# Cross attention with a mixture of experts: another order of events in the pipelined attention

### What is the reference?

```python
def _L0_xattn_ref(x, latents, ln_m_g, ln_m_b, ln_l_g, ln_l_b, Wq, Wkv, Wout):
    heads, dim_head = (16, 64)
    scale = dim_head ** (-0.5)
    x = layer_norm(x, ln_m_g, ln_m_b)
    lat = layer_norm(latents, ln_l_g, ln_l_b)
    q = lat @ Wq
    kv_input = jnp.concatenate([x, lat], axis=1)
    k, v = jnp.split(kv_input @ Wkv, 2, axis=-1)
    q, k, v = (split_heads(q), split_heads(k), split_heads(v))
    dots = jnp.einsum('bhid,bhjd->bhij', q, k) * scale
    attn = jax.nn.softmax(dots, axis=-1)
    out = jnp.einsum('bhij,bhjd->bhid', attn, v)
    out = out.transpose(0, 2, 1, 3).reshape(b, m, heads * dim_head)
    return out @ Wout
# x = x + xattn(context, layernorm(x)); then x = x + ffn(layernorm(x)), 32 experts, top 4
```

### Which lines change?

Only the order in the list is changed, and one event is cut in two. The high parts of q and k become events of their own, `hi`; those of q come in two lots, parts 0 and 1, then 2 and 3, which may stand at different places. In blocks 0 and 2 the projection of q moves between the first two maxima, its second lot behind the sixth score event. In project blocks k and q stand elsewhere among the maxima, and q is followed by the last values and the fourth maximum. `row` for head 1 moves next to `sum`, one score event earlier than `sum` was; `out` and the next block's `row` move too. What is computed is the same.

```diff
-        after = {(0, 0): [own("max", d, 1, 0)],
-                 (0, 5): [own("max", d, 1, 3)],
-                 (0, 8): [],
-                 (1, 0): [old("sum", prev)],
+        def project_q():
+            return [nxt("q", b, n % 2), nxt("hi", "q", b, n % 2, (0, 1))]
+        def project_k(i):
+            return [nxt("k", b, i), nxt("hi", "k", b, i, (0, 1))]
+        q_again, q_low = nxt("hi", "q", b, n % 2, (2, 3)), nxt("lo", "q", b, n % 2)
...
+        first_values = values(own, d, (0, 1, 2))
+        more_values = values(own, d, (3, 4, 5))
+        last_values = values(old, prev, (6, 7, 8))
...
+        after = {(0, 8): [own("row", d, 1), old("sum", prev)],
                  (1, 1): [],
-                 (1, 2): [nxt("max", n, 0, 0)],
-                 (1, 3): values(own, d, (0, 1, 2)) + [old("norm", prev), nxt("max", n, 0, 1)],
-                 (1, 5): [old("out", prev, 0), nxt("max", n, 0, 2)],
-                 (1, 6): [],
-                 (1, 7): [old("out", prev, 1), nxt("row", n, 0)],
-                 (1, 8): []}
-        tail_values = values(old, prev, (6, 7, 8))
+                 (1, 2): [next_max[0]],
+                 (1, 3): first_values + [old("norm", prev), next_max[1]]}
         if project:
-            after[0, 1] = [nxt("k", b, 0), own("max", d, 1, 1)]
-            after[0, 3] = [nxt("lo", "k", b, 0), nxt("k", b, 1), own("max", d, 1, 2)]
-            after[0, 4] = [nxt("lo", "k", b, 1)]
-            after[0, 5] += [nxt("k", b, 2), nxt("lo", "k", b, 2)] + tail_values
-            after[0, 5] += [nxt("q", b, 0), own("row", d, 1)]
-            after[0, 6] = [nxt("lo", "q", b, 0)]
-            after[1, 5] = [old("out", prev, 0), nxt("v", b, 0), nxt("max", n, 0, 2)]
-            after[1, 5] += values(own, d, (3, 4, 5)) + [nxt("v", b, 1), nxt("max", n, 0, 3)]
-            after[1, 6] = [nxt("v", b, 2)]
+            after[0, 0] = [own_max[0]] + project_k(0) + [own_max[1]]
+            after[0, 2] = project_k(1) + [k_low[0], own_max[2]]
+            after[0, 3] = [k_low[1]]
+            after[0, 4] = project_k(2) + [k_low[2]]
+            after[0, 5] = project_q() + [q_again] + last_values + [own_max[3], q_low]
+            after[1, 4] = [out[0], next_max[2]]
+            after[1, 5] = [nxt("v", b, 0), next_max[3]]
+            after[1, 6] = more_values + [nxt("row", n, 0), out[1]]
+            after[1, 7] = [nxt("v", b, 1)]
+            after[1, 8] = [nxt("v", b, 2)]
         else:
-            after[0, 2] = [own("max", d, 1, 1), nxt("q", b, 1), own("max", d, 1, 2)]
-            after[0, 5] += [nxt("lo", "q", b, 1)] + tail_values + [own("row", d, 1)]
-            after[1, 5] += values(own, d, (3, 4, 5)) + [nxt("max", n, 0, 3)]
+            after[0, 0] = [own_max[0]] + project_q() + [own_max[1]]
+            after[0, 3] = [own_max[2]]
+            after[0, 5] = [q_again] + last_values + [q_low, own_max[3]]
+            after[1, 4] = [out[0], next_max[2]]
+            after[1, 6] = [out[1], next_max[3]] + more_values + [nxt("row", n, 0)]
...
-                    if kind in "kq":
+                    if kind == "hi":
...
+                        for part in parts:
+                            h = part % 2
...
-                                for rows in (ROWK[h], OTHER[h]):
-                                    ins = act.activation(q1[h][rows, lo:lo + w], ps_t[jn % 2][ROWK[h], 0:w],
-                                                         ACT.Copy, scale=DH ** -0.5)
-                        ins.then_inc(pair_hi, 1)
+                                ins = act.activation(q1[h][(ROWK if part < 2 else OTHER)[h], lo:lo + w],
+                                                     ps_t[jn % 2][ROWK[h], 0:w], ACT.Copy, scale=DH ** -0.5)
+                        if parts[-1] == (1 if which == "k" else 3):
+                            ins.then_inc(pair_hi, 1)
```

More of the change, by code:

```diff
@@ new lines, in project_k @@
+        def project_k(i):
+            return [nxt("k", b, i), nxt("hi", "k", b, i, (0, 1))]
+        q_again, q_low = nxt("hi", "q", b, n % 2, (2, 3)), nxt("lo", "q", b, n % 2)
+        k_low = [nxt("lo", "k", b, i) for i in range(3)]
+        first_values = values(own, d, (0, 1, 2))
+        more_values = values(own, d, (3, 4, 5))
+        last_values = values(old, prev, (6, 7, 8))
+        own_max = [own("max", d, 1, i) for i in range(4)]
+        next_max = [nxt("max", n, 0, i) for i in range(4)]
@@ new lines, in attention_plan @@
+        out = [old("out", prev, i) for i in range(2)]
+        after = {(0, 8): [own("row", d, 1), old("sum", prev)],
+                 (1, 1): [],
+                 (1, 2): [next_max[0]],
+                 (1, 3): first_values + [old("norm", prev), next_max[1]]}
+        if project:
+            after[0, 0] = [own_max[0]] + project_k(0) + [own_max[1]]
[8 more added lines that the diff above has]
+            after[1, 8] = [nxt("v", b, 2)]
+        else:
+            after[0, 0] = [own_max[0]] + project_q() + [own_max[1]]
[3 more added lines that the diff above has]
+            after[1, 6] = [out[1], next_max[3]] + more_values + [nxt("row", n, 0)]
@@ L110, in attention_plan @@
                 turn += [own("st", d, h, kt)] + ([own("add", d, h, kt)] if kt else []) + after.get((h, kt), [])
[L112 to L117, removed]
+    before = [("w", 0)]
+    for i in range(3):
+        before += [("k", 0, i), ("hi", "k", 0, i, (0, 1)), ("lo", "k", 0, i)]
+    before += [("q", 0, 0), ("hi", "q", 0, 0, (0, 1)), ("hi", "q", 0, 0, (2, 3)), ("v", 0, 0), ("max", 0, 0, 0),
+               ("lo", "q", 0, 0), ("v", 0, 1), ("max", 0, 0, 1), ("v", 0, 2), ("max", 0, 0, 2), ("max", 0, 0, 3),
+               ("row", 0, 0)]
+    before = [(ev, -1) for ev in before]
+    assert sorted(map(str, before)) == sorted(str(item) for item in turn if item[1] == -1)
     def stand_in(ev, back):
@@ L1253, in attend @@
                         act.activation(w_hi[:, :, :, :], w_hp[:, :, 0:2, :], ACT.Copy).then_inc(w_hi_ready, 1)
-                    if kind in "kq":
-                        jn, more = own_job(ev, turn)
-                        lo, w = ((0, 512), (512, 512), (S, CT))[ev[2]]
+                    if kind == "hi":
+                        _, which, b, i, parts = ev
+                        jn, more = own_job((which, b, i), turn)
+                        lo, w = ((0, 512), (512, 512), (S, CT))[i]
                         job_filled(act, jn, more)
-                        for h in range(2):
-                            if kind == "k":
-                                ins = act.activation(k1[a][h][ROWK[h], lo:lo + w], ps_t[jn % 2][ROWK[h], 0:w], ACT.Copy)
-                            else:
-                                for rows in (ROWK[h], OTHER[h]):
-                                    ins = act.activation(q1[h][rows, lo:lo + w], ps_t[jn % 2][ROWK[h], 0:w],
-                                                         ACT.Copy, scale=DH ** -0.5)
-                        ins.then_inc(pair_hi, 1)
+                        for part in parts:
+                            h = part % 2
+                            if which == "k":
+                                ins = act.activation(k1[b][h][ROWK[h], lo:lo + w], ps_t[jn % 2][ROWK[h], 0:w], ACT.Copy)
+                            else:
+                                ins = act.activation(q1[h][(ROWK if part < 2 else OTHER)[h], lo:lo + w],
+                                                     ps_t[jn % 2][ROWK[h], 0:w], ACT.Copy, scale=DH ** -0.5)
+                        if parts[-1] == (1 if which == "k" else 3):
+                            ins.then_inc(pair_hi, 1)
                     if kind == "v":
```

### What did one profiled run look like?

One profiled execution on the slowest core, in us unless ns is written; L12 is line 12 of the kernel. 1 busy time (PEld: TensorE's weight loads), 2 busy tenths in 40 slices (PEclk: granted clock), 3 DMA queues, 4 the chain that ended last, 5 costly groups with the idle time before them and its releaser, 6 DMA issues.

```text
span 1885.0 us, 25548 instructions
## 1 busy us (share of the span) xinstructions
PE 1563.7 (83%) x7946; PEld 1099.8 (58%) x7946; DVE 1023.2 (54%) x1423; ACT 799.9 (42%) x1543; POOL 889.3 (47%) x775
## 2 busy tenths in 40 slices
PE   2798899898998998999899898649689999999800
PEld 2555555555555555555555555347589999999800
DVE  5455555556456456455555555474356666666533
ACT  2344444444434434444444443242256666666500
POOL 4356656656556566566565566416701101011175
PEclk8799999999999999999999999859889999999955
DMA  9000000000000000000000000102255455455236
GB/s 302 12 21 12 1 21 13 1 12 20 0 12 10 10 12 8 12 12 8 12 12 8 12 13 1 52 15 78 97 193 180 157 183 181 160 180 182 69 106 117
DMA packets 82412, 118.25 MB, mean 63 GB/s; under 512 B 7940, under 2 KB 56775, under 8 KB 82375
## 3 DMA queue, kind: packets, MB, share of 16 engines
q1 hardware_dynamic: 72647, 90.52, 15.5%
q0 software_dynamic: 9728, 27.28, 5.0%
HBM read 77.29 MB, written 31.46 MB: 58 GB/s over the span
## 4 chain that ended last, share of the span: by engine, by line
PE 61%; POOL 12%; issue 11%; DVE 9%; ACT 5%; DMA 1%; POOLq 0%; ACTq 0%; DVEq 0%; SPq 0%
PE ps_o L709 10%; PE ps_t L623 9%; PE ps_m L674 6%; PE ps_m L623 6%; PE ps_st L623 6%; PE ps_st L694 4%; PE ps_st L698 4%; POOL arena L537 4%; PE ps_o L805 4%; PE ps_m L805 4%; POOL x_slots L562 3%; PE ps_t L729 3%; DVE arena_r L991 3%; POOL arena L587 3%; ACT arena L1289 2%
## 5 line engine op out<-in xcount | busy, mean ns | idle before, releaser
L537 POOL TENSOR_TENSOR arena<-arena 128x512 f32<-128x512 f32 (+1 forms) x512 | 655.2, 1281 | 465.5 <-ACT arena L1289 436.2
L991 DVE TENSOR_REDUCE arena_r<-ps_m 128x1 fp32r<-128x1101 f32 x256 | 332.3, 1298 | 296.7 <-PE ps_m L674 296.3
L1289 ACT ACTIVATE arena<-ps_st 128x512 f32<-128x512 f32 (+1 forms) x576 | 323.7, 595 | 380.0 <-PE ps_st L698 368.4
L694 PE MATMUL ps_st<-arena_r 128*128 128x512 f32 (+1 forms) x576 | 259.3, 450 | 55.4 <-ACT arena L1289 55.4
L709 PE MATMUL ps_o<-arena 128*64 128x512 f32 (+1 forms) x1152 | 277.1, 617 | 0.0
L698 PE MATMUL ps_st<-arena_r 68*128 68x512 f32 (+2 forms) x576 | 238.4, 414 | 17.7 <-DVE arena_r L998 17.6
L674 PE MATMUL ps_m<-arena_r 128*128 128x512 f32 (+1 forms) x768 | 192.1, 360 | 24.3 <-DVE arena_r L991 24.3
L571 POOL DMA_DIRECT2D y_slots<-arena x32 | 23.2, 726 | 382.1 <-ACT arena L1370 343.9
L674 PEld LDWEIGHTS ps_m<-arena_r 128*128 128x128 f32 x768 | 139.0, 194 | 105.0 <-DVE arena_r L991 69.0
L694 PEld LDWEIGHTS ps_st<-arena_r 128*128 128x128 f32 (+1 forms) x576 | 109.4, 190 | 141.9 <-ACT arena L1289 104.4
L623 PE MATMUL ps_m<-arena_r 128*128 128x320 f32 (+1 forms) x864 | 161.1, 322 | 3.6 <-DVE arena L1162 2.4
(11 more groups left out here) (144 smaller groups left out, 1928.2 us busy)
## 6 DMA issues: line engine op xcount, KB each, us to landing
arena<-in_L_ffn_wg_dram SPq DMA_DIRECT2D x32, 512.0 KB, 3.7
arena<-in_L_ffn_wu_dram SPq DMA_DIRECT2D x32, 512.0 KB, 4.8
arena<-in_L_ffn_wd_dram SPq DMA_DIRECT2D x32, 512.0 KB, 6.5
x_slots<-zeros SPq DMA_DIRECT2D x1, 10240.0 KB
arena_r<-arena_r SPq DMA_DIRECT2D x32, 275.2 KB, 3.6
arena<-x_slots SPq DMA_DIRECT2D x32, 256.0 KB, 2.7
y_slots<-arena POOLq DMA_DIRECT2D x32, 256.0 KB, 5.6
x_sb<-in_x_dram SPq DMA_DIRECT2D x2, 1024.0 KB, 7.4
```

The source lines that it names most:

```text
L537: pool.tensor_tensor(acc, probsT[0:rows, h, 0, :] if kt == 1 else acc, probsT[0:rows, h, kt, :], ALU.add).then_inc(added, 1)
L694: pe.matmul(ps_st[0:rows, n % 2, :], k1[b][h][:, r], q1[h][:, c:c + 512], start=True, stop=False)
L991: dve.tensor_reduce(neg[h][:, c:c + 1], scores_m[:, 0:KEYS], AX.X, ALU.max, negate=True)\
L1289: act.activation(probsT[0:rows, h, kt, :], ps_st[0:rows, n % 2, :], ACT.Exp)\
```

### How long did it take before?

| what | value |
|---|---|
| time, median of 3 runs | 1882.86 us (1881.72 to 1882.87) |
| the profiled execution's own time | 1886.68 us |
| its span in the trace | 1885.0 us |
| busy: TensorE, VectorE, GpSimd, ScalarE | 1563.7, 1023.2, 889.3, 799.9 us |
| mean granted TensorE clock over the span | 0.924 |
| 565 to 720 us, 155.0 us of attention: TensorE busy, granted clock | 140.30 us, 0.97 |

### Faster or slower?

Faster: a run takes 3.4% less time than it did.

The kernel takes 1818.74 us after the change (median of 8 runs, 1816.88 to 1820.56) against 1882.86 us before. The ratio is 0.9662, with a 95% interval from 0.9651 to 0.9672: 64 us faster. The profiled execution took 1820.24 us, its span is 1818.6 us.

The account below looks back on a forecast made before the run. TensorE was taken to bound the kernel. About 9 us a turn of its waits would go, about 2 us come back through GpSimd's norm: net 7, 56 us in eight turns, from 1882.9 to about 1827 us, between 1800 and 1862.

Parts of the forecast that it names:

- 4.3 us of waits ahead of the short key tile: Project blocks, exponentials ahead of the short key tile: most of the 4.3 us a turn was expected to go.
- 2.8 us ahead of other score tiles: Other blocks, exponentials ahead of other score tiles: perhaps 1.5 of the 2.8 us a turn go.
- 2.9 us of waits for reductions: TensorE's waits for reductions of maxima: about 1.5 of the 2.9 us a turn go.
- 2.3 us for the row product: Next block's row, given two score events of cover: about 2 of the 2.3 us a turn go.
- 2 us a turn for the earlier output job: Output job waiting for GpSimd's norm, one score event earlier: about 0.5 us a block, 2 us a turn, come back.
- The wait of the sum for q's low part: Project blocks: sum may also wait for q's low part; no size given.
- 7 us a turn: Net gain taken for each turn of 143 us, after about 9 us of gains and the GpSimd cost.
- eight turns: Whole kernel: 7 us a turn counted in eight turns, 56 us.
- The rival: GpSimd's adds into the norm set block length, 0.5 us more in 32 blocks: about 1899 us; slower by over 0.2%: 0.09.

### Why was the prediction right, and where its sum was not?

The main cause of the gain is that the copies of q's high parts no longer stand on ScalarE ahead of exponentials that TensorE waits for. With q's part of the change alone the kernel took 1820.06 us, against 1882.7 us before and 1818.74 us with the whole change. Two things follow from it. The waits for exponentials fell, from 7.1 to 2.6 us in a turn, and to 1.3 us with q's part alone. And the granted clock, which fell to 0.50 after such waits, stays at 1.00 in all seven full turns. The clock has a price of its own: with matmuls that nothing reads put into the waits of the old order, which takes away no dependence, the kernel took 1860.67 us, 22 us less.

Moving q is enough for the gain, but not the only way to a part of it. With q's copies put back ahead of the exponentials and all else changed, the kernel took 1847.53 us, 35 us less than before. In a turn of that kernel that ran at 1.00, TensorE was busy for 126.0 us instead of 130.1, which is 4.1 of the 6.5 us that the turn was shorter (136.9 against 143.4 us). So the rest of the change, too, kept the clock up, in four of seven turns, and nearly all that it gives is contained in what q's move gives: on top of that move it brought 1.3 us, less than the runs can tell.

The prediction, step by step:

- It said that most of the 4.3 us of waits ahead of the short key tile in project blocks would go, because the value matmuls would stand behind q's copies. Right: 0.9 us is left.
- It said that 1.5 of the 2.8 us ahead of other score tiles would go. About right: 1.0 us went.
- It said that 1.5 of 2.9 us of waits for reductions and 2 of 2.3 us for the row product would go, and counted 3.5 us for them. The waits went altogether, 5.2 us, but once q had moved this brought hardly anything: with them all left in place and only q moved, a turn took 134.7 us, against 133.7 us with the whole change. The new places that removed them made others. A projection waits 1.4 us for the bank of a low part of k, where 0.3 us was left with only q moved, the sum 1.5 us for the bank of q's low part, and the waits for exponentials are 2.6 instead of 1.3 us; only the wait for the norm is shorter, 1.4 us instead of 2.0. At both ends of attention the new places cost about what they gave in between. The first reciprocal came 4.6 us later than with only q moved (at 119.47 instead of 114.86 us). In the last turn, which projects nothing, the three intervals between reciprocals took 85.0 us, against 83.1 before and 82.4 with only q moved: there the granted clock of the changed kernel was 0.96 instead of 1.00, with 0.50 from 1112 to 1116 us, behind waits of 1.40 and 0.38 us for reductions of maxima.
- It charged 2 us a turn for the earlier output job behind GpSimd's norm. That wait grew from 0.8 to 1.4 us, so 0.6 us was the price. The wait of the sum for q's low part was named, but left out of the sum; the one for the low part of k was missed.
- It left out the clock. The sum of waits was taken as the whole price of standing still, and the rows that showed slow matmuls behind a wait were not read. In a turn the same matmuls are busy for 3.4 us less at 1.00 than at 0.96. This is the step that failed, and it is why 7 us a turn became 9.7. In the kernel before, the clock was 0.50 in the 2 us stretch behind a wait of 1.38 us, 0.83 in the next and 1.00 in the one after, while TensorE was busy for 2.00, 2.00 and 1.79 us of them. The Trainium skill, in "TensorE: Matmul & The Clock Gate", section "What's actually happening", says of the gate that "the default state is throttled, and activity releases the throttle". The rise in these rows agrees with that.
- It multiplied by eight turns. The first seven turns gave 66 us (from the first reciprocal to the 29th, 1002.9 us before and 936.8 us after), the last one took 2 us back.

So the direction, the mechanism and the range held, and the likeliest time was 8 us too long: 56 us were forecast and 64 measured. The waits by themselves came out close to the forecast 7 us a turn: TensorE's idle time fell by 6.4 us. Some of that is luck, for errors offset each other: the waits for exponentials fell by 4.5 us instead of some 5.5, those on VectorE by 2.3 net of the new ones instead of 3.5, and the norm took back 0.6 instead of 2. What the sum lacked is the clock's 3.4 us. The rival, in which GpSimd's adds take everything back and 16 us more, did not come about: the output job's wait for the norm stayed at 1.4 us a turn.

What stays open is why the clock falls after one wait and not after another of the same length. With the changed kernel's cover of q undone, four of seven turns had 8.9 to 9.2 us of waits for exponentials, the longest 2.2 us, at a clock of 1.00, and the other three, with 8.7 us, ran at 0.96 to 0.98; before, 7.1 us with a longest of 1.9 us came with 0.96 in six of seven turns. In that kernel the waits on VectorE for maxima and the row product were gone, before they were there; that this is the reason was not tried, and it can't be all of it, since turns of one execution differ. With the cover undone in project blocks alone, the six turns after the first, with 6.6 to 6.8 us of such waits each, even alternated between 0.99 (135.3 to 135.4 us) and 0.97 (137.7 to 138.2 us).

### What carries over to other kernels?

In a list that all engines walk in order, look for the engine that a long helper job holds while another engine waits for its regular small ones, and place the job beside work that the waiting engine can do meanwhile, or cut it in two. Price a wait of TensorE with the slow matmuls behind it, by comparing the same group's duration there with its duration elsewhere. Waits on one engine are not a sum of savings, since here new places took away 5.2 us of them and made 2.9 us of others: try the part that removes the longest alone before rearranging the rest.

### What did the hardware show?

A wait of 1.38 us was followed by a stretch at half clock in the old order, which made twelve value matmuls take 3.94 instead of 2.80 us; with the project blocks alone repaired, a wait of 1.39 us at the same place was followed by none (1.00 in that turn). Twenty added matmuls a turn, whose results nothing reads, made a turn 3.7 us shorter.
